# VectorE adds h to x in 55 slices in the fourth layer, in place of seven GpSimd additions in the last stage

### What is the reference?

```python
h = maximum(layernorm(x), 0)
x_j = h[col]                                            # gather, one row of 16 per edge
m = silu(einsum('ei,ej,ijh->eh', x_j, edge_attr, W_msg) * norm_msg)
m = m @ W_msg_lin * norm_lin
agg = segment_sum(m, row, num_segments=N)
u = silu(einsum('ni,nh,ihk->nk', h, agg, W_upd) * norm_upd) @ W_upd_lin * norm_lin
out = x + (h + u)
```

### Which lines change?

GpSimd's seven additions of h to x (128x1792) in the last stage are gone, and its `finish` waits once for a signal of VectorE. In the fourth layer's edge groups VectorE adds h to x in slices, one for each group: 256 columns in the first 43 groups and 128 in the other 12. The slice stands behind the group's reduction and ahead of the running sums of the group before. The arithmetic is the same, in another order.

```diff
             def finish(c):
                 xs = x[:, bass.ds(c * CW, CW)]
                 pool.wait_ge(up["emptied"], bank_U(c, 3) + 1)
-                pool.wait_ge(up["resid"], c + 1)
+                if c == 0:
+                    pool.wait_ge(up["resid"], 1)
                 nc.gpsimd.tensor_tensor(xs, xs, tC, ALU.add).then_inc(up["done"], 1)

             def update(c, first):
-                xs = x[:, bass.ds(c * CW, CW)]
                 for q in range(QUADS):
                     if q == 17 and not first:
                         finish(c - 1)
-                    if q == 21:
-                        nc.gpsimd.tensor_tensor(xs, xs, h[:, bass.ds(c * CW, CW)], ALU.add).then_inc(up["resid"], 1)
-
                     w, hf = products(q)
...
+                def residual(g):
+                    o, nb = root_block(g)
+                    xs, hs = [t[:, o * P:(o + nb) * P] for t in (x, h)]
+                    k = V.tensor_tensor(xs, xs, hs, ALU.add)
+                    if g == GROUPS - 1:
+                        k.then_inc(up["resid"], 1)
+
                 for g in range(GROUPS):
                     messages(g)
                     if l == 3:
+                        residual(g)
                         if g:
                             run(g - 1)
                         dve.wait_ge(e["silu"], g + 1)
...
-            dve.wait_ge(up["resid"], NCH)
             for j, (b0, nb) in enumerate(PARTS):
```

### What does the profiler show before the change?

How to read it: one execution, slowest core, us unless ns; L and a number is a source line. 1 busy time by engine, 2 the same in 40 slices (tenths; PEclk the granted TensorE clock), 3 DMA queues, 4 the chain that set the end, 5 groups by cost and what they waited for, 6 DMA issues and landing times.

```text
span 4013.3 us, 28541 instructions
## 1 busy us (share of the span) xinstructions
PE 1919.0 (48%) x7574; PEld 1368.4 (34%) x7574; DVE 2771.8 (69%) x4103; ACT 1182.7 (29%) x2921; POOL 2718.9 (68%) x2767
## 2 busy tenths in 40 slices
PE   1200025555410000566665047777723666669998
PEld 0000013443300000445553036666513555554444
DVE  9991026666672000678786978988987888878898
ACT  1010013333340000445553344444523444430111
POOL 4777777777777777777774057766705777756777
PEclk6555557777755555788887578888866888889999
DMA  6011013333541000233335223333442333341110
GB/s 189 9 45 36 8 43 121 121 121 120 106 135 36 5 5 5 76 116 118 116 117 117 87 83 109 113 108 111 110 156 77 119 120 119 122 103 43 32 37 28
DMA packets 192773, 345.55 MB, mean 86 GB/s; under 512 B 81018, under 2 KB 159466, under 8 KB 164067
## 3 DMA queue, kind: packets, MB, share of 16 engines
q1 hardware_dynamic: 103104, 287.51, 19.5%
q0 software_dynamic: 81344, 21.38, 7.8%
q10 hardware_dynamic: 8164, 34.85, 2.3%
HBM read 66.26 MB, written 277.24 MB: 86 GB/s over the span
## 4 chain that ended last, share of the span: by engine, by line
POOL 53%; issue 18%; PE 14%; DVE 13%; DMA 1%; SPq 1%; ACT 0%; POOLq 0%; DVEq 0%
POOL rows L507 31%; POOL edges_by_dst L489 9%; POOL edges_by_src L489 9%; PE psK L586 6%; DVE natS L1239 6%; PE psX L734 5%; PE psX L645 2%; POOL natD L531 1%; DVE h L1129 1%; DVE natS L1369 1%; DVE psX L1126 1%; POOL x L527 1%; POOL x L519 1%; PE psK L715 1%; DMA rows<-table,rec 0%
## 5 line engine op out<-in xcount | busy, mean ns | idle before, releaser
L507 POOL DMA_INDIRECT rows<-table,rec x1760 | 1670.9, 949 | 865.3 <-issue 526.3
L586 PE MATMUL psK<-work 128*128 128x256 f32 x2640 | 816.9, 475 | 637.3 <-DVE work L1219 309.8
L586 PEld LDWEIGHTS psK<-work 128*128 128x128 f32 x2640 | 634.3, 248 | 800.5 <-issue 667.1
L860 ACT ACTIVATE work<-iota,rec 128x128 f32<-128x128 f32 x1760 | 536.2, 391 | 588.5 <-PE psK L586 342.8
L1239 DVE SCALAR_TENSOR_TENSOR natS<-natS,keep,psK 128x256 f32<-128x256 f32 x1069 | 513.5, 480 | 70.6 <-PE psK L586 29.8
L1219 DVE TENSOR_TENSOR work<-at_hi,psX 128x2048 f32<-128x2048 f32 x220 | 502.3, 2283 | 4.2 <-ACT psX L905 0.4
L489 POOL DMA_INDIRECT edges_by_dst<-natD,pos x391 | 375.4, 960 | 168.5 <-issue 126.9
L489 POOL DMA_INDIRECT edges_by_src<-natS,pos x391 | 375.2, 960 | 127.1 <-issue 127.1
L734 PE MATMUL psX<-natD,work 128*128 128x512 f32 x784 | 348.3, 596 | 17.6 <-DMA work<-scan_by_column 9.5
L531 POOL TENSOR_TENSOR natD<-natS 128x512 f32<-128x512 f32 x196 | 244.3, 1265 | 118.6 <-DVE natS L1369 118.6
L654 PE MATMUL psX<-ident,natD 128*128 128x128 f32 x220 | 38.7, 303 | 587.5 <-DVE natD L1251 587.2
(11 more groups left out here) (157 smaller groups left out, 2605.2 us busy)
## 6 DMA issues: line engine op xcount, KB each, us to landing
scan<-natS SPq DMA_DIRECT2D x110, 1024.0 KB
scan<-natD SPq DMA_DIRECT2D x28, 1024.0 KB
scan_by_column<-work SPq DMA_DIRECT2D x28, 1024.0 KB
rows<-table,rec POOLq DMA_INDIRECT x1760
scan<-work SPq DMA_DIRECT2D x27, 1024.0 KB
scan_by_column<-natS SPq DMA_DIRECT2D x27, 1024.0 KB
table<-h ACTq DMA_DIRECT2D x28, 896.0 KB, 3.6
work<-scan SPq DMA_DIRECT2D x126, 128.0 KB, 2.0
```

The lines of the kernel that those rows point to most:

```text
L507: pool.indirect_dma_start(out=rows[k][:, u * D:(u + 1) * D], out_offset=None, in_=table.ap(), in_offset=bass.IndirectOffsetOnAxis(ap=rec[k ...
L586: k = nc.tensor.matmul(psK[:, o:o + BW], lo, spread[par][:, o:o + BW], start=True, stop=True)
L860: a = S.activation(to[:, t * P:(t + 1) * P], iota1[:, :], ACT.Abs, bias=field(l, g % RING, LO[ORDER[l]])[:, t, :])
```

### How fast was the old version?

| | us |
|---|---|
| time, median of 3 runs | 4018.26 (4015.35 to 4021.06) |
| profiled execution, its time | 4015.06 |
| profiled execution, span | 4013.3 |
| PE busy in the span | 1919.0 (48%) |
| DVE busy | 2771.8 (69%) |
| ACT busy | 1182.7 (29%) |
| POOL busy | 2718.9 (68%) |
| GpSimd's row gathers L507, busy, all layers | 1670.9 (1760 of them) |
| mean granted TensorE clock | 0.734 |

### What was expected?

The prediction took TensorE to pace the last stage and GpSimd's gathers the fourth layer's groups. From 4018.3 us it took 8.9 (stops 8.1, end 0.8) and added 0.3 for slices: 4009.7 us, range 4005 to 4016.5.

### What happened to the run time?

The edit hardly moved the run time (-0.24%).

| | before | changed |
|---|---|---|
| time, median of 18 runs each | 4018.19 us | 4007.57 us |
| ratio to before, 95% interval | | 0.9976 [0.9969, 0.9983] |
| span of the profiled execution | 4013.3 us | 4003.8 us |
| POOL busy / DVE busy | 2718.9 / 2771.8 us | 2689.8 / 2787.6 us |

By the ratio, which leaves out one execution of before that took 4199.63 us, the change saves 0.0024 x 4018 = 9.6 us (6.8 to 12.5). The busy time of GpSimd falls by 29 us and that of VectorE rises by 16.

What follows compares the result with a forecast made beforehand.

Steps and rivals of the forecast that it cites:

- Six stops, 8.1 us: Last stage, chunks 1 to 6: removing GpSimd's x+h additions ends TensorE's six 1.36 us waits for VectorE's multiply, saving 8.1 us.
- The end, 0.8 us: End of the last stage: without GpSimd's lag its last halving begins at once, saving about 0.8 us more.
- The slices, 0.3 us: Fourth layer: VectorE's 55 slices, some 16 us of work, fall into slack behind GpSimd's gathers; only the last group costs 0.3 us.
- The strongest way to the other side: Fourth layer: VectorE's reads delay gathers or slack lies elsewhere; all 55 slices count, 7.6 us more, 4026 us; slower had chance 0.07.
- faster and no change: Whole kernel: faster by over 0.2% (8.0 us) had chance 0.52, within 0.2% had 0.41.

### Why was the prediction right, and which of its terms were off?

**Main cause.** In each chunk of the last stage but the first GpSimd made two additions of 4 us, of the update and of h to x, four steps apart. The first made its next halving 3.5 us late; it won back 0.5 us in each of the four steps, and with the second addition it was 5.4 us behind (3.5 - 2.0 + 3.9). VectorE, which may run three steps ahead in a ring of four buffers, leaves it 3.9 us, and so had to wait 1.57 us once a chunk; TensorE stopped with it. The change removes the second addition, and with it all six stops. This is shown, not only argued: with GpSimd's h addition kept but moved from step 21 to step 5 of a chunk's 28 it was never more than 3.5 us late, and the kernel took 4009.8 and 4008.3 us in two series, against 4019.8 and 4019.4 before (ratios 0.9971 and 0.9973), and the change itself has 0.9976 [0.9969, 0.9983]. Taking work off GpSimd was not needed; it was enough to set its two additions further apart.

**Six stops, 8.1 us.** The prediction had GpSimd's two additions stop VectorE's multiply, and TensorE with it, once in each of chunks 1 to 6. The stops, their number and their origin were right. The size was read from TensorE's idle time, 1.36 us each, and was too small, because the prediction took TensorE alone for the pace: the chunk's period fell by 1.7 us (54.4 to 52.7), and from the stage's first product to the end of the last multiply 10.1 us went away. Where the stop falls TensorE and VectorE both need about 1.72 us for a step, and neither has slack to make up for it. VectorE's idle rows say 1.57 us a stop, 9.7 us in all with the end's 0.25. Neither engine's idle column holds the full price; the period does.

**The end, 0.8 us.** The prediction expected the last reduction that much earlier once GpSimd's last halving need not wait (the two times that it compares, 3998.0 and 3997.3, are 0.7 us apart). Measured: only 0.3 to 0.4 us. The last reduction of before started 2.03 us after the last multiply's end (3999.30 against 3997.27). With the lag gone VectorE still has four reductions of 0.6 us to make before the activation can start: 2.40 us from the multiply to the activation where it was 2.75. The prediction let GpSimd's halving begin earlier and forgot what VectorE had in line.

**The slices, 0.3 us.** The prediction let VectorE's 55 slices fall into its slack behind the gathers and charged only the last. That they cost little is right; 0.3 us itself is too small to be resolved. Their rows last 0.39 us each, 21.3 us in all, where 16 were forecast (256 columns take 0.42 and 128 take 0.28 us, so the time shrinks less than the columns do), but rows that follow one another overlap, and VectorE's busy time rose by 16. The gathers, 1.25 us each, pace the groups, and most of the slices' time goes into VectorE's wait for TensorE's sums, which fell by 13 us over the layer. With the slices left out the ratio was 0.9976 as well, and with the slices added to the kernel before it was 1.0001 [0.9991, 1.0011]. Done three times over they cost some 5 us for 43 more, so the slack is real, and nearly full then. In the first pair of traces the fourth layer was 3.7 us longer with the change; a second execution of the same kernel had it 1.0 us longer than before, and within 0.3 us of the kernels with the addition at step 5 or with no addition of h at all. So most of the 3.7 us is scatter between executions; a price of 1 or 2 us is neither shown nor ruled out.

**The strongest way to the other side.** The prediction's rival, that VectorE's new reads would hold up the gathers, did not come about: a gather takes 947 ns with the change, 946 before.

**The sum.** With what the traces show, and the forecast's 0.3 us kept for the slices, 10.1 + 0.4 - 0.3 = 10.2 us, against 8.6 forecast and 9.6 (6.8 to 12.5) measured. The times alone would bear out either sum; it is the traces that show the stops priced 2.0 us too low and the end 0.4 us too high. The likeliest time, 4009.7 us, was 2.1 us above the 4007.57 measured, inside the range of 4005 to 4016.5. That faster and no change were given nearly even chances came from the stops read too small: with 1.7 us each, the forecast gain would have stood clear of the 8.0 us that part the two, though the measured interval still holds 8.0.

The Trainium skill, "GPSIMD Engine Reference", section 3.1, says that an elementwise add of two fp32 inputs takes GpSimd 1.96 times what it takes VectorE, at 2048 columns. The trace agrees: adding one 128x1792 tile to another took 3.99 us on GpSimd and 2.02 us on VectorE, 1.98 times.

### What carries over to other kernels?

An engine off the critical path costs nothing until its lag exceeds what the ring of buffers holds: add up the long instructions that stand closer together than it needs to recover, and spread them before moving them to another engine. Here the ring bore a lag of 3.9 us, one addition made 3.5 and two made 5.4, and one edit of a step number was worth the same 10 us. The price of a repeated stop is to be read from the change in period (1.7 us here); the idle time of the engine that waits first (1.57) came nearer to it than that of the engine behind it (1.36). A difference of 3 us in one stretch of one pair of traces, where nothing releases it, needs a second execution before it is put down to the change.

### What did the runs show of the hardware?

- The last stage begins after 9.5 us in which TensorE waits for a load. The clock granted in its first 20 us was 0.92 in one execution of the changed kernel and 0.87 in the next, and in its last 12 us, after 4.0 us of waiting, 0.82 and 0.64; from 3640 to 3963 us it was 1.00 in both, the 2.4 GHz level. These two places hold the 2.2 us between the last stages of the two executions. In the next, TensorE's first product began 0.7 us earlier, yet the clock granted from 3623 to 3625 us was still 0.50, where it was 0.92 in the first. The Trainium skill, "TensorE: Matmul & The Clock Gate", Part 1, says that the moment of the rise shifts from run to run with the same kernel; these two executions agree with it.
- In all kernels with at most one slice, TensorE took up the last four groups of gathered rows late: mostly 1.3 to 1.5 us after the group's last gather up to group 50, then 2.2 to 2.9, 5.0 to 6.3, 5.9 to 8.4 and 6.4 to 9.1 us. It was there before the change too, and its cause was not tried.
- The same stretch of layer 4 took 587.4 and 584.7 us in two executions of the changed kernel. Of the 2.7 us, 0.9 stand in the gathers' own span (550.4 against 549.5 us) and 1.2 between the last gather's end and TensorE's transpose of its rows (9.1 against 7.9 us).
